# One product in three rounded passes instead of full float32, behind another product, with the order of ScalarE, VectorE and GpSimd changed around it

## What was changed

W_v of group B is made in three rounded passes instead of in full float32. Its data, the squares of group B, are rounded by ScalarE into `ksqB_hi` (the tile of xt_hi) and their low part is made by VectorE. On TensorE the product moves behind `project_out_A`. W_v's high half is now made by VectorE, W_o's high half earlier by ScalarE, and W_o's low half by GpSimd instead of VectorE. On ScalarE gelu of group B's gate reads PSUM directly and moves ahead of group B's tanh (one table load more in all); group B's third input-gate tanh moves behind the three roots, and the relu and the square of W_k's product run once on both channel blocks. On VectorE the third channel of the gated input, of its multiplication by the root and of the recurrence follows the first two, and convolution taps and mixing alternate. GpSimd adds the carried taps behind the others.

```diff
         euler = sb("euler", [P, KH])
-        table_probe = sb("table_probe", [P, 1 + 7])
+        table_probe = sb("table_probe", [P, 1 + 8])
         z_hi = [zA_hi, y_hi]
...
         ksq_lo = zA_lo[:, 0:KD, :]
+        ksqB_hi, ksqB_lo = xt_hi[:, :, :], xt_lo[:, :, :]
...
         w_loaded = {n: sem(f"w_loaded_{n}") for n in WCOL}
-        w_hi_ready = {n: sem(f"w_hi_ready_{n}") for n in SPLIT if n not in ("W_r", "W_v")}
+        w_hi_ready = {n: sem(f"w_hi_ready_{n}") for n in SPLIT}
         w_lo_ready = {n: sem(f"w_lo_ready_{n}") for n in SPLIT}
-        W_rv = ("W_r", "W_v")
-        w_rv_hi_ready = sem("w_rv_hi_ready")
         p_loaded = sem("p_loaded")
...
             def project_v_B():
-                for k in range(KD):
-                    pe.wait_ge(ksq_ready, k + 2)
-                    for c in range(KD):
-                        if k == 0:
-                            pe.wait_ge(k_taken, c + 2)
-                        last = mm(v_psum[B][:, c, :], full_weight("W_v", k, c * P, (c + 1) * P), ksq[:, k, :],
-                                  start=(k == 0), stop=(k == KD - 1))
-                last.then_inc(v_ready, 1)
+                pe.wait_ge(k_taken, 2)
+                pe.wait_ge(ksq_hi_ready, 2)
+                for c in range(KD):
+                    product(v_psum[B][:, c, :], "W_v", c, ksqB_hi, ksqB_lo, ksq_lo_ready if c == 0 else None, 2
+                            ).then_inc(vB_ready[c], 1)
...
             project_r(B)
+            project_out_A()
             project_v_B()
-            project_out_A()
             project_out_B()
...
-            def take_gate_B():
+            def gelu_gate_B():
                 act.wait_ge(gate_ready, 2)
...
                 act.wait_ge(w_lo_ready["Wg"], 1)
-                nc.scalar.activation(z[B][:, :, :], psB[:, :, :], ACT.Copy).then_inc(gate_taken, 1)
-            def gelu_gate_B():
-                act.wait_ge(gate_taken, 3)
-                nc.scalar.activation(z[B][:, :, :], z[B][:, :, :], ACT.Gelu).then_inc(gelu_ready, 1)
-            def square_k(g, k, part):
+                nc.scalar.activation(z[B][:, :, :], psB[:, :, :], ACT.Gelu).then_inc(gate_taken, 1)
+            def high_ksq_B():
+                act.wait_ge(ksq_ready, 2)
+                act.wait_ge(gate_ready, 2)
+                nc.scalar.activation(ksqB_hi, ksq[:, :, :], ACT.Copy).then_inc(ksq_hi_ready, 1)
+            def square_k(g):
...
                     act.wait_ge(ksq_lo_ready, 1)
-                nc.scalar.activation(ksq[:, k, :], k_psum[g][:, k, :], ACT.Relu).then_inc(k_taken, 1)
-                act.wait_ge(k_taken, part + 1)
-                nc.scalar.activation(ksq[:, k, :], ksq[:, k, :], ACT.Square).then_inc(ksq_ready, 1)
+                nc.scalar.activation(ksq[:, :, :], k_psum[g][:, 0:KD, :], ACT.Relu).then_inc(k_taken, 1)
+                act.wait_ge(k_taken, g + 1)
+                nc.scalar.activation(ksq[:, :, :], ksq[:, :, :], ACT.Square).then_inc(ksq_ready, 1)
...
                 else:
-                    act.wait_ge(conv_tap[0][c], 2)
+                    act.wait_ge(carried[c], 1)
                     act.wait_ge(rg_ready[KH - 1], 1)
...
             take_xt(2, slice(0, T))
-            for name in W_rv:
-                act.wait_ge(w_loaded[name], 16)
-            nc.scalar.activation(span(w_hi, W_rv), raw_span(W_rv), ACT.Copy).then_inc(w_rv_hi_ready, 1)
+            round_weight("W_r")
+            round_weight("Wo")
             for c in range(KH):
...
             beta(A, slice(0, KH)).then_inc(beta_ready, 1)
-            preload_table(ACT.Exp, 4)
-            take_gate_B()
-            round_weight("Wo")
+            preload_table(ACT.Gelu, 4)
+            gelu_gate_B()
+            preload_table(ACT.Exp, 5)
             act.wait_ge(w_lo_ready["lru_Wi"], 1)
-            for c in range(KH):
-                tanh_recurrence_gate(B, c)
-                decay(B, c)
+            tanh_recurrence_gate(B, 0)
+            tanh_recurrence_gate(B, 1)
+            decay(B, 0)
+            tanh_recurrence_gate(B, 2)
+            decay(B, 1)
+            decay(B, 2)
             act.wait_ge(w_lo_ready["lru_Wg"], 1)
             tanh_input_gate(B, 0)
-            tanh_input_gate(B, 1)
             act.wait_ge(z_ready, 1)
             nc.scalar.activation(z_hi[A][:, :, :], z[A][:, :, :], ACT.Copy).then_inc(z_hi_ready, 1)
+            tanh_input_gate(B, 1)
+            preload_table(ACT.Sqrt, 6)
+            for c in range(KH):
+                beta(B, slice(c, c + 1)).then_inc(betaB_ready[c], 1)
+            preload_table(ACT.Gelu, 7)
             tanh_input_gate(B, 2)
-            preload_table(ACT.Sqrt, 5)
-            beta(B, slice(0, 1)).then_inc(betaB_ready[0], 1)
-            square_k(B, slice(0, 1), 1)
-            beta(B, slice(1, 2)).then_inc(betaB_ready[1], 1)
-            square_k(B, slice(1, 2), 2)
-            beta(B, slice(2, 3)).then_inc(betaB_ready[2], 1)
-            preload_table(ACT.Gelu, 6)
-            gelu_gate_B()
+            square_k(B)
+            high_ksq_B()
             tanh_receptance(B)
...
-            def input_gated_B():
-                for c in range(KH):
+            def input_gated_B(channels):
+                for c in range(channels.start, channels.stop):
                     dve.wait_ge(ig_taken[c], 2)
-                V.scalar_tensor_tensor(out=hb[B][:, :, :], in0=hb[B][:, :, :], scalar=1.0, in1=y[:, :, :],
-                                       op0=ALU.add, op1=ALU.mult).then_inc(iyB_ready, 1)
+                V.scalar_tensor_tensor(out=hb[B][:, channels, :], in0=hb[B][:, channels, :], scalar=1.0,
+                                       in1=y[:, channels, :], op0=ALU.add, op1=ALU.mult).then_inc(iyB_ready, 1)
+            def times_beta_B(c):
+                dve.wait_ge(iyB_ready, 2 if c == 2 else 1)
+                dve.wait_ge(betaB_ready[c], 1)
+                V.tensor_tensor(hb[B][:, c, :], hb[B][:, c, :], a2[B][:, c, :], ALU.mult).then_inc(xbB_ready[c], 1)
+            def recurrence_B(c):
+                dve.wait_ge(xbB_ready[c], 1)
+                V.tensor_tensor_scan(hb[B][:, c, :], alpha[B][:, c, :], hb[B][:, c, :], hb[A][:, c, T - 1:T],
+                                     ALU.mult, ALU.add).then_inc(hB_ready[c], 1)
...
                 dve.wait_ge(r_taken, 2)
-                dve.wait_ge(v_ready, 2)
+                dve.wait_ge(vB_ready[c], 1)
                 if c == 0:
...
                 V.tensor_tensor(ksq_lo, ksq[:, :, :], ksq_hi.bitcast(F32), ALU.subtract).then_inc(ksq_lo_ready, 1)
+            def gated_B(c):
+                dve.wait_ge(hB_ready[c], 1)
+                V.tensor_tensor(z[B][:, c, :], z[B][:, c, :], hb[B][:, c, :], ALU.mult).then_inc(zB_ready[c], 1)
+            def low_z_B(c):
+                dve.wait_ge(zB_hi_ready[c], 1)
+                V.tensor_tensor(z_lo[B][:, c, :], z[B][:, c, :], z_hi[B][:, c, :].bitcast(F32), ALU.subtract
+                                ).then_inc(zB_lo_ready[c], 1)
+            def split_ksq_B():
+                dve.wait_ge(ksq_hi_ready, 2)
+                V.tensor_tensor(ksqB_lo, ksq[:, :, :], ksqB_hi.bitcast(F32), ALU.subtract).then_inc(ksq_lo_ready, 1)
...
             split_ksq_A()
+            dve.wait_ge(w_loaded["W_v"], 16)
+            V.tensor_copy(whole(w_hi, "W_v"), raw["W_v"]).then_inc(w_hi_ready["W_v"], 1)
             split_weight("W_k")
...
                 tap(B, n, 1)
-            for n in (2, 1, 0):
-                tap(B, n, 2)
-            mix_k(B)
-            mix_r(B)
-            dve.wait_ge(xk_ready, KD + 1)
-            dve.wait_ge(xr_ready, 2)
+            tap(B, 2, 2)
+            mix_k(B, 0)
+            tap(B, 1, 2)
+            mix_k(B, 1)
+            tap(B, 0, 2)
+            for k in range(KD):
+                mix_r(B, k)
+            dve.wait_ge(xk_ready, 2 * KD)
+            dve.wait_ge(xr_ready, 2 * KD)
             V.tensor_copy(mixed_hi[:, :, :], mixed[:, :, :]).then_inc(mixed_hi_ready, 1)
...
             V.tensor_tensor(z[A][:, :, :], z[A][:, :, :], hb[A][:, :, :], ALU.mult).then_inc(z_ready, 1)
-            split_weight("Wo")
             square_alpha_B()
...
                             ).then_inc(z_lo_ready, 1)
-            input_gated_B()
-            for c in range(KH):
-                dve.wait_ge(betaB_ready[c], 1)
-                dve.wait_ge(iyB_ready, 1)
-                V.tensor_tensor(hb[B][:, c, :], hb[B][:, c, :], a2[B][:, c, :], ALU.mult).then_inc(xbB_ready[c], 1)
-                dve.wait_ge(xbB_ready[c], 1)
-                V.tensor_tensor_scan(hb[B][:, c, :], alpha[B][:, c, :], hb[B][:, c, :], hb[A][:, c, T - 1:T],
-                                     ALU.mult, ALU.add).then_inc(hB_ready[c], 1)
-            dve.wait_ge(gelu_ready, 1)
-            for c in range(KH):
-                dve.wait_ge(hB_ready[c], 1)
-                V.tensor_tensor(z[B][:, c, :], z[B][:, c, :], hb[B][:, c, :], ALU.mult).then_inc(zB_ready[c], 1)
-                if c == 0:
-                    receptance_times_v_B(0)
```

(62 more changed lines are left out.)

## The computation

```python
def hawk(x):                                   # H = 384, D = 256
    gate, u = x @ Wg.T, x @ Wi.T
    y = causal_conv4(u, conv_w) + conv_b
    ig = sigmoid(y @ lru_Wi.T + lru_bi)
    rg = sigmoid(y @ lru_Wg.T + lru_bg)
    alpha = exp(-8 * softplus(lam) * rg)
    h = scan(alpha, sqrt(1 - alpha ** 2 + 1e-06) * ig * y)   # h[t] = alpha[t] * h[t-1] + ...
    return (gelu(gate) * h) @ Wo.T

def rwkv(x):                                   # x_prev: x one token earlier
    xr = mu_r * x + (1 - mu_r) * x_prev
    xk = mu_k * x + (1 - mu_k) * x_prev
    return sigmoid(xr @ W_r.T) * (square(relu(xk @ W_k.T)) @ W_v.T)

xn = layernorm(x)
return x + hawk(xn) + rwkv(xn)
```

## Baseline

| | before |
|---|---|
| time, median of 3 (lowest to highest) | 93.22 us (93.11 to 93.48) |
| time of the profiled execution | 93.11 us |
| its span on the slowest core, core 7 | 90.9 us |
| spans of cores 0 to 5, of core 6 | 80.4 to 80.8 us, 90.8 us |
| granted clock, cores 0 to 5; 6 and 7 | 0.996 to 1.000; 0.84 |
| PE, DVE, ACT, POOL busy (core 7) | 86.4, 70.4, 62.5, 17.4 us |

### Its profile

How to read it: one execution, slowest core, us unless ns; L and a number is a source line. 1 busy time by engine, 2 the same in 40 slices (tenths; PEclk the granted TensorE clock), 3 DMA queues, 4 the chain that set the end, 5 groups by cost and what they waited for, 6 DMA issues and landing times.

```text
span 90.9 us, 1041 instructions; the slowest of 8 cores (80.4 to 90.9 us)
## 1 busy us (share of the span) xinstructions
PE 86.4 (95%) x347; PEld 68.6 (75%) x347; DVE 70.4 (77%) x101; ACT 62.5 (69%) x88; POOL 17.4 (19%) x52
## 2 busy tenths in 40 slices
PE   3999999999999999999999999999999999999970
PEld 3998983446888888888888888888888873688860
DVE  0398999959976954999997989994719999699060
ACT  6019699498859299798679999179489899850000
POOL 4007987850082000083000000000000000000000
PEclk9999998888888888888888888888888888888888
DMA  2924977287810150000000000000000000000524
GB/s 14 309 87 115 266 195 238 80 214 206 320 46 0 44 187 4 0 0 4 0 7 0 0 0 0 0 0 0 0 0 0 0 0 0 0 0 7 231 86 145
DMA packets 3141, 6.37 MB, mean 70 GB/s; under 512 B 448, under 2 KB 704, under 8 KB 3136
## 3 DMA queue, kind: packets, MB, share of 16 engines
q1 hardware_dynamic: 3136, 6.31, 24.4%
HBM read 5.26 MB, written 1.05 MB: 69 GB/s over the span
## 4 chain that ended last, share of the span: by engine, by line
PE 88%; DMA 4%; DVE 2%; ACT 1%; SPq 0%; issue 0%
PE psA L336 34%; PE psB L336 31%; PE psC L336 12%; PE psA L546 5%; PE psC L546 5%; DMA x_in<-x 4%; PE psC L378 1%; DVE stats L820 1%; DVE xn L840 1%; PE psB L369 0%; DVE acc L962 0%; ACT w_hi L631 0%; SPq L300 0%; ACT std L637 0%; ACT xt_hi L644 0%
## 5 line engine op out<-in xcount | busy, mean ns | idle before, releaser
L902 DVE SCALAR_TENSOR_TENSOR y<-psA,par,y 128x511 f32<-128x511 f32 (+2 forms) x18 | 12.5, 739 | 0.2
L738 ACT ACT_TABLE_LOAD x7 | 9.0, 1283 | 0.8 <-PEq L1189 0.7
L336 PE MATMUL psB<-y_hi,w_lo 128*128 128x512 f32 x18 | 7.8, 433 | 0.0
L336 PE MATMUL psB<-y_hi,w_hi 128*128 128x512 f32 x18 | 7.8, 433 | 0.0
L336 PE MATMUL psB<-ident 128*128 128x128 f32 x28 | 5.7, 385 | 1.5 <-POOL minus_half L1130 1.5
L336 PEld LDWEIGHTS psB<-ident 128*128 128x128 f32 x28 | 5.3, 291 | 1.5 <-POOL minus_half L1130 1.5
L336 PE MATMUL psA<-y_hi,w_hi 128*128 128x512 f32 x18 | 6.1, 433 | 0.0
L336 PE MATMUL psA<-y_hi,w_lo 128*128 128x512 f32 x18 | 6.1, 433 | 0.0
L336 PE MATMUL psB<-y_lo,w_hi 128*128 128x512 f32 x18 | 5.7, 433 | 0.0
L879 DVE SCALAR_TENSOR_TENSOR mixed<-mixed,par,xt 128x512 f32<-128x512 f32 x8 | 5.5, 746 | 0.1
L820 DVE BATCH_NORM_STATS2 stats<-x_in 128x6 f32<-128x256 f32 x8 | 3.0, 417 | 3.0 <-DMA x_in<-x 2.9
(11 more groups left out here) (162 smaller groups left out, 224.3 us busy)
## 6 DMA issues: line engine op xcount, KB each, us to landing
x_in<-x SPq DMA_DIRECT2D x4, 256.0 KB, 3.7
x_in<-x_t SPq DMA_DIRECT2D x2, 512.0 KB, 6.1
z<-weights SPq DMA_DIRECT2D x2, 384.0 KB, 4.6
w_full<-weights SPq DMA_DIRECT2D x3, 256.0 KB, 5.6
out_t<-acc SPq DMA_DIRECT2D x3, 256.0 KB, 2.4
a<-weights SPq DMA_DIRECT2D x1, 576.0 KB, 7.2
hb<-weights SPq DMA_DIRECT2D x1, 576.0 KB, 5.4
w_full<-weights SPq DMA_DIRECT2D x1, 384.0 KB, 7.8
```

Source lines behind the costliest of these rows:

```text
L336: return nc.tensor.matmul(dst, lhs, rhs, start=start, stop=stop)
L738: nc.scalar.activation(table_probe[:, 1 + n:2 + n], table_probe[:, 0:1], function)
L902: V.scalar_tensor_tensor(out=y[:, c, late:T], in0=u_psum[:, c, 0:T - late], scalar=pcol("conv_w", c * TAPS + n), in1=y[:, c, late:T], op0= ...
```

## On the chip

Run time went down by 1.0%.

| | before | after |
|---|---|---|
| time, median (lowest to highest), 4 runs each | 93.25 us (93.11 to 93.48) | 92.24 us (92.16 to 93.35) |
| time of the profiled execution | 93.11 us | 92.18 us |
| its span, slowest core | 90.9 us (core 7) | 90.2 us (core 6) |
| granted clock of that core | 0.838 | 0.840 |

The ratio after to before is 0.9895, 95% interval 0.9873 to 0.9918: the kernel is 1.0 us faster. The ratio is taken of the runs recorded as fast; the one of 93.35 us, in which cores 2 and 3 were slower than all the others, is not among them. Two further runs of the kernel after took 92.09 and 92.23 us.

What follows compares the result with a forecast made beforehand. The prediction took TensorE on the slowest core, busy 10.00 of every 10 us from 10 to 80 us, as the bound. Its sum was 93.2 - 1.05 + 0.1 = 92.25 us, between 91.6 and 93.1.

Steps and rivals of the forecast that it cites:

- The mechanism: Slowest core: time falls by what leaves TensorE, 1.05 us in the second group's W_v product, unless a new wait opens.
- the 0.1 us given back for the stores: First group's stores come about a microsecond later and bunch with the last ones, adding 0.1 us to the time.
- A full float32 product costs four passes: Second group's W_v on TensorE: three passes for four at 0.262 us each, 3.15 us, 1.05 us less.
- fills the time until the rounded squares are ready: First output product runs 74.4 to 79.1 us; ScalarE's rounded squares come near 75.5, 3.6 us ahead of W_v.
- The low parts of z arrive in time: Last product on z: begins at 82.2, takes low parts 2.4 us later; VectorE ends near 84.4, tight but fits.
- the strongest way to a slower kernel: VectorE's longer tail runs behind TensorE, costs 1.7 us where 1.05 was won: 93.9 us; slower given 0.06.
- W_o's low half on GpSimd and the third tanh behind the roots: Off TensorE: GpSimd's W_o half has over 30 us of slack; with the tanh moved, squares are 3.6 us ahead.

## Review

### Why the prediction was right

It forecast 92.25 us, and 92.24 us was measured (ratio 0.9895, 0.9873 to 0.9918). The mechanism was right and its size too (1.05 us forecast for TensorE, 1.04 measured in the stretch where the gain is made). That the medians meet to 0.01 us is chance: the 0.1 us given back for the stores was not seen, and the time before that stretch alone differs by 0.33 us between the four slower cores of one execution of the kernel after (74.20 to 74.53 us).

The main cause: TensorE does four passes less. On the core that sets the time, TensorE runs from 10 us to its end without a wait, from 20 us on at a granted clock of 0.81, where a pass of 128x512 takes 0.262 us. The second group's W_v product went from sixteen passes (4.20 us in the chain of waits) to twelve (3.15 us), and the time from the end of the W_r product to the end of VectorE's last operation went from 14.14 to 13.10 us. With the product alone put back into full float32, behind the output product and with all the rest of the change kept, the product took 4.20 us, that stretch 14.15 us and the kernel 93.02 us. With four of the sixteen passes simply left out of the kernel before, the stretch was 13.10 us and the kernel took 92.09 us. So the passes make the gain. By the medians the product is worth 0.78 us with the new order kept and 1.19 us in the old order; these depart by up to 0.3 us from the 1.05 us that the stretch shows. The kernel before spread from 92.76 to 93.63 us in one set of runs, and no run explains the rest.

Point by point:

- A full float32 product costs four passes, so three rounded ones save a quarter of it. Right: 4.20 to 3.15 us. The Trainium skill, page "FP8 and Floating Point Precision", section "TensorE Precision Notes", describes true float32 as four passes through the array, high and low half of each operand against each other; the trace agrees, 4.20 us for four products being 16 x 0.262. The three-pass form leaves out the product of the two low halves.
- The first output product (`project_out_A`), put ahead of the W_v product, fills the time until the rounded squares are ready. Right: it ran from 74.5 to 79.25 us, the squares came at 75.14 (forecast 75.5). This is what the move is for, and the prediction did not price the other order: with the three-pass product back at its old place TensorE began it 0.92 us late, waiting for ScalarE's rounding, and lost another 0.31 us in the product, and the kernel took 93.31 us, no faster than before. The fewer passes make the gain, and the order keeps it.
- The low parts of z arrive in time. Right: ready at 84.40 us (forecast 84.4). It is less tight than the forecast made it, which set this against the first pass that reads a low part (near 84.6, measured 84.61); the last low part is read only by the third, at about 85.13. Here lay the strongest way to a slower kernel, a longer tail on VectorE, priced at 1.7 us. It is longer: r times v now waits for the W_v product, VectorE stands idle 2.67 us before it, and of the 3.0 us of slack before, 0.7 us is left. The smallest slack is one step earlier and was not priced: the two multiplications by r end at 81.63 and 83.21 us, 0.6 us ahead of the passes of the second output product that wait for them (82.24 and 83.81 us).
- W_o's low half on GpSimd and the third tanh behind the roots cost and bring nothing on the path: right. With both put back the stretch was 13.09 us and the kernel took 92.45 us. GpSimd takes 1.86 us for W_o's low half and VectorE took 0.95 us, but GpSimd's three halves are done at 42.4 us, and W_o's is first read near 74.6.
- The first group's stores come later and bunch with the last, for 0.1 us given back. They come later and bunch: they are issued from 85.03 us instead of 83.65, 1.4 us ahead of the last group's instead of 3.6. No cost is seen: from VectorE's last operation to the end of the profiled execution's time it was 4.60 us before and 4.55 us after. This term of the sum, +0.1 us, is not confirmed: the runs show no cost in its place.

The rows behind the last two points. GpSimd's three low halves in the kernel after, from its timeline (start, us, what):

```profile
38.05 4.34 POOL L1144 TENSOR_TENSOR w_lo<-w_full,w_hi 128x512 fp32r<-128x512 f32 x3 [9.89 <-ACT y L665]
```

The issue of the first group's two stores and the last group's three, before and then after:

```profile
83.65 0.95 SPq L327 DMA_DIRECT2D out_t<-acc  x2
87.29 1.59 SPq L330 DMA_DIRECT2D out_t<-acc  x3
```

```profile
85.03 0.96 SPq L326 DMA_DIRECT2D out_t<-acc  x2
86.39 1.60 SPq L329 DMA_DIRECT2D out_t<-acc  x3
```

### What to carry to other kernels

Where one engine runs without a wait on the slowest core, a change is worth the work that it takes off that engine, counted in its own unit (here the pass, 0.262 us), and everything moved between the others brings nothing as long as no wait opens (with two of the moved parts put back the stretch stayed at 13.09 us, against 13.10): count the passes first, then check each reader's slack. A form with fewer passes needs its operand rounded first, by another engine; put independent work of the busy engine between (here 4.73 us of output product against 1.23 us that were lost without it). Write down the slack that a change spends: the last low part of z has 0.7 us left of 3.0 and the multiplications by r have 0.6, so the next cut at this place may not be had in full. Take the slack at every clock that the cores run at: with the W_v product at its old place TensorE waited 0.75 us for the rounded squares at a granted clock of 0.81 and 2.5 us at full clock.

### What the runs showed of the hardware

At a granted clock of 1.0 a pass of the full float32 product and a rounded pass do not cost the same. The chain of waits of core 0, which ran at full clock, of the kernel before:

```profile
65.96 3.43 PE psA L336 x8
69.40 4.09 PE psC L546 x18
```

and of the kernel after:

```profile
65.55 4.08 PE psC L542 x18
69.63 2.72 PE psA L335 x12
```

A pass of the full product is 3.43 / 16 = 0.214 us, a rounded one 4.09 / 18 = 0.227 and 2.72 / 12 = 0.227 us; so the change takes 0.71 us off the product there, not a quarter of 3.43. At 0.81 both cost 0.262 us. The reason for the difference was not looked for.

The slower clock held pairs of cores. In the profiled run of the kernel before, cores 6 and 7 had a mean of 0.84 and cores 4 and 5 about 1.00. In the changed kernel with the W_v product back in full float32 it was cores 2 and 3 alone, and with that product back ahead of the first output product cores 0 and 1 (0.84, the others 0.98 to 1.00); in the profiled run of the changed kernel it was cores 4 to 7. The time was that of a slow core in each case (a span of 89.7 to 91.3 us, where the others had 80 to 84), and two runs of the changed kernel, one with four slow cores and one with all eight, took 92.18 and 92.16 us: between four and eight slow cores no difference shows. The clock stood at 0.81 from 20 us to the end, between its levels of 1.2 and 2.4 GHz, and TensorE was busy without a break in the 10 us in which it fell.

The Trainium skill, page "TensorE: Matmul & The Clock Gate", section "Seeing it yourself", has a peak-current limiter that takes a whole die to 13/16 of the clock; 512 columns at 13/16 of 2.4 GHz are 0.2626 us, an estimate from that page, and the pass of 0.262 us agrees with it. That it holds a whole die does not agree: here two of a die's four cores ran at 0.84 and the other two at 1.00.
